# Writing eight filler blocks late instead of early, and starting the first round of tiles one step sooner

### Which function is being tuned?

```python
xW = x @ Wx + b                                  # (128, 64, 256)
h_t = tanh(h_{t-1} @ Wh + xW[:, t])              # 64 steps, one after the other
logits = hs @ router_w.T + router_b              # 8 experts
probs = softmax(logits); top1 = argmax(probs); weights = max(probs)
y = hs @ expert_w[top1].T + expert_b[top1]       # per token
out = x + y * weights
```

### What does the change do?

`FILL = 50` replaces the fixed 2, so SyncE issues the eight filler writes (264 KB each) in steps 50 to 57 of its loop. And the first round's tiles, whose table is that of time step 12, stand nine steps behind it and not ten: tiles 0 to 4 move from steps 22 to 26 to steps 21 to 25. All other tiles keep their steps. What follows from `STEP` moves too: `SEEDED` (from which time step ScalarE seeds the accumulator with the bias, in place of a matmul) goes from 25 to 24, and `HALVES` (steps without a tile, in which tanh is done in two halves) gains step 26 and loses step 21.

```diff
-    STEP.append(max(STEP[-1] + 1 if STEP else 0, _n + (10 if _n < SLOW else 9)))
+    STEP.append(max(STEP[-1] + 1 if STEP else 0, _n + 9))
...
+FILL = 50
...
-                if 2 <= t < 2 + E:
-                    sp.dma_start(srt[(t - 2) * CAP:(t - 2) * CAP + P, :], filler[:, :]).then_inc(filled, 16)
+                if FILL <= t < FILL + E:
+                    sp.dma_start(srt[(t - FILL) * CAP:(t - FILL) * CAP + P, :], filler[:, :]).then_inc(filled, 16)
```

### What did one profiled run look like?

How to read it: one execution, slowest core, us unless ns; L and a number is a source line. 1 busy time by engine, 2 the same in 40 slices (tenths; PEclk the granted TensorE clock), 3 DMA queues, 4 the chain that set the end, 5 groups by cost and what they waited for, 6 DMA issues and landing times.

```text
span 232.7 us, 5855 instructions
## 1 busy us (share of the span) xinstructions
PE 208.5 (90%) x1708; PEld 197.0 (85%) x1708; DVE 167.5 (72%) x721; ACT 123.4 (53%) x460; POOL 142.7 (61%) x168
## 2 busy tenths in 40 slices
PE   6999999897999999999999999999995998899400
PEld 3889999797999899999999999999984898899400
DVE  1567788885785798688777887798898767799500
ACT  2678878754666657575757574856541122233100
POOL 8000543615737477777777777676777776777750
PEclk9999999999999999999999999999998579999965
DMA  6999999869979998999999889848987359987210
GB/s 211 406 390 390 395 402 313 275 202 301 361 277 303 346 327 291 281 363 390 327 295 411 270 298 309 323 182 243 379 254 287 149 181 388 388 268 230 95 41 0
DMA packets 31814, 67.13 MB, mean 288 GB/s; under 512 B 4257, under 2 KB 13221, under 8 KB 31654
## 3 DMA queue, kind: packets, MB, share of 16 engines
q1 hardware_dynamic: 22836, 40.65, 53.7%
q0 software_dynamic: 8528, 25.70, 27.8%
q10 hardware_dynamic: 420, 0.40, 0.6%
HBM read 38.89 MB, written 28.77 MB: 291 GB/s over the span
## 4 chain that ended last, share of the span: by engine, by line
PE 76%; DVE 7%; DMA 6%; issue 3%; SPq 2%; POOL 2%; ACT 2%; DVEq 0%; ACTq 0%; POOLq 0%
PE acc L768 43%; PE py L768 18%; PE hTp L820 7%; PE tTp L860 5%; DMA ring<-weT 5%; PE prk L768 2%; POOL out L414 2%; PE hTp L860 2%; DVE hs_lo L705 1%; DVE tile_out L717 1%; DMA out<-tile_out,tile_id 1%; DVE hl L581 1%; ACT hs_hi L513 1%; SPq L312 1%; DVE scan L655 0%
## 5 line engine op out<-in xcount | busy, mean ns | idle before, releaser
L404 POOL DMA_INDIRECT sorted_rows<-rows,slot x64 | 66.8, 1044 | 56.9 <-DVE slot L635 39.4
L414 POOL DMA_INDIRECT out<-tile_out,ring x55 | 54.6, 993 | 19.9 <-issue 14.0
L581 DVE TENSOR_TENSOR hl<-hTp,hh 128x128 fp32r<-128x128 f32 x128 | 31.0, 284 | 15.9 <-ACT hh L483 15.2
L768 PE MATMUL acc<-wx_lo,x_hi 128*128 128x256 f32 x124 | 40.0, 323 | 0.0
L717 DVE SCALAR_TENSOR_TENSOR tile_out<-py,ring 128x256 f32<-128x256 f32 x52 | 25.1, 483 | 19.0 <-PE py L768 18.6
L768 PE MATMUL acc<-whr_hi,hh 128*128 128x264 f32 (+1 forms) x128 | 36.6, 306 | 0.1
L768 PE MATMUL acc<-whr_lo,hh 128*128 128x264 f32 (+1 forms) x128 | 33.8, 285 | 0.0
L483 ACT CAST hh<-hTp 128x128 fp32r<-128x128 f32 x128 | 27.8, 268 | 11.1 <-PE hTp L820 10.9
L465 ACT ACTIVATE rows<-acc 128x256 f32<-128x256 f32 x40 | 15.4, 384 | 34.4 <-PE acc L768 34.4
L768 PE MATMUL acc<-wx_hi,x_hi 128*128 128x256 f32 x124 | 32.1, 281 | 0.0
L768 PE MATMUL acc<-whr_hi,hl 128*128 128x264 f32 (+1 forms) x128 | 26.6, 289 | 2.3 <-issue 1.7
(11 more groups left out here) (129 smaller groups left out, 518.3 us busy)
## 6 DMA issues: line engine op xcount, KB each, us to landing
ring<-sorted_rows SPq DMA_DIRECT2D x71, 264.0 KB, 4.8
rows<-x SPq DMA_DIRECT2D x16, 512.0 KB, 9.7
xg<-xT SPq DMA_DIRECT2D x15, 512.0 KB, 5.7
sorted_rows<-filler SPq DMA_DIRECT2D x8, 264.0 KB, 9.5
ring<-weT SPq DMA_DIRECT2D x1, 2048.0 KB, 11.0
sorted_rows<-rows,slot POOLq DMA_INDIRECT x64, 6.2
out<-tile_out,ring POOLq DMA_INDIRECT x55, 5.7
xg<-xT SPq DMA_DIRECT2D x1, 384.0 KB, 5.0
```

What stands on the lines that cost most here:

```text
L404: pool.indirect_dma_start(out=srt[:, :], out_offset=bass.IndirectOffsetOnAxis(ap=slot[:, t:t + 1], axis=0), in_=rows[v][:, s, :], in_offse ...
L414: pool.indirect_dma_start(out=out_rows, out_offset=bass.IndirectOffsetOnAxis(ap=index, axis=0), in_=tile_out[q % RO][:, :], in_offset=None ...
L581: V.tensor_tensor(hl[:, k, :], hTp[k][:, 0:P], hh[:, k, :].bitcast(F32), ALU.subtract).then_inc(lo_ready, 1)
L768: return nc.tensor.matmul(out_, lhsT, rhs, start=start, stop=stop, skip_group_check=True)
```

### What were the times without the change?

| | before |
|---|---|
| median of 3 runs | 236.14 us (234.85 to 236.67) |
| profiled execution, its own time | 234.45 us |
| its span | 232.7 us |
| TensorE (PE) busy | 208.5 us, 90% |
| VectorE (DVE) busy | 167.5 us, 72% |
| ScalarE (ACT) busy | 123.4 us, 53% |
| GpSimd (POOL) busy | 142.7 us, 61% |
| mean granted TensorE clock, share of full speed | 0.957 |
| DMA | 67.13 MB, mean 288 GB/s |
| chain that ended last | PE 76%, DVE 7%, DMA 6%, issue 3% |

### What did the forecast say?

TensorE's work was taken to bound the kernel where the change acts. +1.3 us (wait) - 0.2 us (start) + 0 us (filler's new place) gave +1.1 us, partly absorbed: forecast +0.6 us, 236.7 us, range 234.8 to 238.4 us.

### Did it help?

Slower: a run takes 0.68% more time than it did.

| | before | after |
|---|---|---|
| median | 234.87 us (233.31 to 237.52, 22 runs) | 236.72 us (235.03 to 238.73, 22 runs) |
| profiled execution, its own time | 234.45 us | 237.62 us |
| its span | 232.7 us | 235.9 us |
| ratio to before | | 1.0068, interval 1.0045 to 1.0092 |

The change makes the kernel slower by 0.68%, 1.6 us. The ratio is taken from executions in the faster of two states alone, so it can differ a little from the quotient of the two medians (1.0079 here, 1.85 us). The 22 runs of the kernel before, which include the three that were known ahead of the prediction, have a lower median than those three (234.87 against 236.14 us), so the time after, 236.72 us, is close to what was forecast, but from a lower start. The profiled pair differs by 3.2 us, more than the medians do: one execution of each shows where time can go, not how much goes there on average.

What follows compares the result with a forecast made beforehand.

Steps and rivals of the forecast that it cites:

- the term of 0 us for the filler's new place: Burst of tile loads at 137.9 us: the 2.1 MB of filler moved there costs 0 us, as those loads have slack.
- TensorE is almost never idle: From 50 us to 172 us: TensorE's work, the same before and after, bounds the kernel.
- The wait for tile 0 (+1.3 us): Step 20: tile 0 is used at 52.8 us, its load lands from 53.8 us; TensorE loses 1.0 to 2.4 us, 1.3 taken.
- The prediction's own way to the other side: Up to step 20: without filler tile 0's load lands sooner, no wait arises, earlier weights and rows save time; range's low end 234.8 us.
- Nothing behind step 29 comes sooner by design: Steps after the first five tiles: the next round stays in step 29, so nothing behind is pulled forward.
- The gain at the start (0.2 us): Start of the kernel: 2.1 MB of filler leave a full DMA, but TensorE idles only 0.2 us of ten: 0.2 us gained.

### Why the forecast of slightly slower was right, and what was wrong in its sum

- **The main cause is the late filler, through TensorE's table reads, and most of all one of them.** At the opening of each round TensorE's sequencer reads the round's matrix numbers from SBUF into registers, and later matmuls wait for it. Under the filler writes, in step 52 at about 143 us, such a read took 2.41 us with the change and 2.28 us with the late filler alone, against 0.96 us in the kernel before and 1.00 us with the early tiles alone; TensorE stood still for 1.50 and 1.33 us, against nothing. The late filler alone made the kernel 1.0083 times as long (1.0045 to 1.0121), all of the change's 1.0068. Without any of TensorE's table reads, the kernel took 231.82 us with the filler late and 231.94 us with it early. With only the read of step 52 left out, the kernel with the late filler took 233.42 us against 235.32 us for the kernel before, a ratio of 0.9944. That this one read carries the whole cost is likely and not shown: the kernel with this read out and the filler early wasn't run.
- **The step that failed was the term of 0 us for the filler's new place.** It rested on "Those loads have several steps of slack". That held for the tile loads: no tile load of that round was waited for, and without table reads the late filler had no measurable cost. But it asked only who waits for a transfer, and not who reads memory while the transfers run. The kernel before showed such a pause, 1.17 us of "issue" at 56.27 us, in the very step where its first round opens, though the prediction says of this stretch that TensorE is almost never idle; it was not followed up. "Issue" is time for which the profile names no releaser, and a line in the program that reads registers stood exactly there. The term should have been about +1.9 us.
- **The wait for tile 0 (+1.3 us) was right in kind and too large.** In the changed kernel's trace it doesn't arise: the load was issued at 49.10 us and used at 52.68 us, so it took less than 3.6 us. With tiles 0 to 4 moved alone and the filler early, the load landed 3.93 us after its issue at 49.67 us, and TensorE waited 0.59 us. The forecast took 4.7 us, the landing of the second load; of tile 0's own the trace of before gave only an upper limit (used at 55.2 us). The prediction's own way to the other side, that with the filler gone this load lands sooner and no wait arises, fits the two traces, but one trace of each doesn't show that the filler is the reason.
- **Moving tiles 0 to 4 alone** gave a ratio of 1.0027 (0.9991 to 1.0063): no effect that can be measured. The one trace pair has the changed kernel 0.7 us ahead at step 29, of which 0.37 us is only a shorter pause at the first round's table read (0.80 against 1.17 us). Nothing behind step 29 comes sooner by design, which the prediction had right.
- **The gain at the start (0.2 us) did not arise.** Without the filler the DMA share from 20 to 40 us fell from 1.02 to 0.82, and TensorE, already busy for all 20 us, began step 20 at 52.45 us against 52.44 us. Here the full DMA cost nothing, since nothing waited for it.
- **The number fitted by cancellation.** The forecast was +0.6 us on a median of 236.14 us from three runs; measured were +1.6 us on 234.87 us from 22. The wait, taken too large, stood in for the pause that wasn't foreseen. That the number came close is luck in this sense; that the kernel got slower, and by less than 1%, was forecast.
- The page "DMA: Bandwidth & Descriptors" of the Trainium skill, section "Latency and other measured facts", gives about 600 ns as the floor of a tensor_load. For eight numbers the traces about agree: 0.59 to 2.41 us. For the round of four numbers they show 0.33 and 0.34 us, below it, and there the measurement decides.

### What carries over to other kernels?

When a transfer is moved, look not only at who waits for it but at what reads memory in its new place: register reads at the opening of a round stand in line on the busiest engine, and the one that came under the moved writes took more than twice as long as before. A pause called "issue" that returns at the same place of the program is worth reading against the code. Where a transfer must be late, put it behind the loads that are needed soon; eight writes placed ahead of them "because the queue was idle" cost 2.3%.

### What did the runs show of the hardware that was not expected?

- A register read of eight table numbers by TensorE took between 0.59 and 2.41 us in the traces. From steps 36, 44 and 52 of four traces, a read of about 1.0 us or less hides, and the pause is what goes beyond about 0.95 us: 1.80 us gave 0.85 us, 1.96 us gave 1.00 us, 2.28 us gave 1.33 us, 2.41 us gave 1.50 us. Both filler-laden reads are the longest, but two others of 1.80 and 1.96 us (steps 36 and 44) had no filler near them, so filler is not the only thing that goes with a long read. Nor is it the traffic as such: with the filler ahead of the round the read took 0.59 us at 407 GB/s, and with the early tiles alone one at 165.1 us took 0.83 us at 414 GB/s. Why the reads under the filler writes are long, no run here shows.
- Dense transfers alone did not slow TensorE's matmuls: at 389 and 391 GB/s it was busy for ten of ten microseconds once the read was gone.
- After standing still for 5.39 us, TensorE ran at a mean granted clock of 0.72 from 140 to 150 us and 0.94 in the next ten; from 147 to 150 us, right behind the pause, it was 0.50, the lower of its two levels, 1.2 GHz; matmuls that take 0.28 us at 2.4 GHz took 0.42 us there.
